# Mixture of experts: every token through every expert, or rows sorted by expert and gathered back

**Profiler page.** How to read it: one execution, slowest core, us unless ns; L and a number is a source line. 1 busy time by engine, 2 the same in 40 slices (tenths; PEclk the granted TensorE clock), 3 DMA queues, 4 the chain that set the end, 5 groups by cost and what they waited for, 6 DMA issues and landing times.

```text
span 1224.7 us, 13783 instructions
## 1 busy us (share of the span) xinstructions
PE 929.7 (76%) x3960; PEld 700.9 (57%) x3960; DVE 922.6 (75%) x1323; ACT 489.6 (40%) x911; POOL 528.2 (43%) x311
## 2 busy tenths in 40 slices
PE   4845549668689899577689899486789896677996
PEld 2434435256468685165477785165468683554885
DVE  2699996589999966689999965789789965322233
ACT  3534423544246434454345424454245421211442
POOL 1266540453457740533367730544257741001553
PEclk9855558778669999678679899678579997665999
DMA  5100101201023211101023211201023212000331
GB/s 193 36 35 35 52 1 35 70 35 61 18 70 121 77 45 54 70 35 61 18 78 127 73 36 55 85 18 61 18 72 119 86 35 91 21 1 9 117 109 42
DMA packets 38254, 72.61 MB, mean 59 GB/s; under 512 B 3871, under 2 KB 12712, under 8 KB 38174
## 3 DMA queue, kind: packets, MB, share of 16 engines
q1 hardware_dynamic: 38174, 71.65, 17.8%
HBM read 65.14 MB, written 2.30 MB: 55 GB/s over the span
## 4 chain that ended last, share of the span: by engine, by line
PE 45%; DVE 23%; issue 20%; POOL 6%; ACT 3%; DVEq 1%; POOLq 0%; DMA 0%; ACTq 0%; SPq 0%
PE ps L862 11%; DVE hs L1051 7%; PE ps L939 7%; PE ps L718 6%; PE ps L797 5%; POOL dbu L531 4%; DVE yacc L1103 4%; PE ps L836 3%; PE ps L791 2%; PE ps L825 2%; DVE work L1219 2%; PE ps L881 2%; PE ps L776 2%; DVE xn L1014 1%; POOL work L563 1%
## 5 line engine op out<-in xcount | busy, mean ns | idle before, releaser
L531 POOL TENSOR_TENSOR dbu<-v,bbc 128x1024 f32<-128x1024 f32 x128 | 308.9, 2418 | 257.3 <-DVE hs L1051 136.3
L1051 DVE TENSOR_TENSOR_SCAN hs<-ps,carry,dbu 128x512 f32<-128x512 f32 x256 | 313.3, 1266 | 10.1 <-ACT ps L627 8.2
L627 ACT ACTIVATE ps<-delta,neg_a 128x512 f32<-128x512 f32 x256 | 175.7, 692 | 300.5 <-DVE hs L1051 300.4
L718 PE MATMUL ps<-ident,hs 128*128 128x128 f32 x1024 | 189.1, 344 | 116.5 <-DVE yacc L1103 99.5
L718 PEld LDWEIGHTS ps<-ident,hs 128*128 128x128 f32 x1024 | 157.0, 180 | 150.0 <-DVE hs L1051 72.4
L1103 DVE SCALAR_TENSOR_TENSOR yacc<-ps,ctok,yacc 128x512 f32<-128x512 f32 x240 | 167.3, 737 | 1.2 <-PE ps L718 1.0
L555 POOL TENSOR_TENSOR w_lo<-w13s,w_hi 128x512 fp32r<-128x512 f32 x72 | 94.5, 1313 | 145.1 <-ACT w_hi L693 145.1
L939 PE MATMUL ps<-w2s,work 128*128 128x256 f32 x576 | 140.4, 388 | 0.3
L939 PEld LDWEIGHTS ps<-w2s,work 128*128 128x128 f32 x576 | 109.0, 196 | 15.9 <-DVE work L1225 1.5
L1219 DVE SCALAR_TENSOR_TENSOR work<-work 128x512 f32<-128x512 f32 x72 | 82.3, 1143 | 46.5 <-POOL work L563 45.6
L862 PE MATMUL ps<-x_hi,w_hi 128*128 128x512 f32 x288 | 107.9, 457 | 9.4 <-DVE work L1225 9.2
(11 more groups left out here) (159 smaller groups left out, 1243.0 us busy)
## 6 DMA issues: line engine op xcount, KB each, us to landing
w13s<-in_w SPq DMA_DIRECT2D x72, 256.0 KB, 2.9
bbc<-brow_dram SPq DMA_DIRECT2D x32, 512.0 KB, 4.0
w2s<-in_w SPq DMA_DIRECT2D x36, 256.0 KB, 2.7
cbc<-comb_dram SPq DMA_DIRECT2D x32, 256.0 KB, 3.5
work<-work SPq DMA_DIRECT2D x16, 256.0 KB, 2.3
xn<-in_x SPq DMA_DIRECT2D x5, 512.0 KB, 5.3
xt<-in_x SPq DMA_DIRECT2D x4, 512.0 KB, 3.6
rope<-in_rope_q SPq DMA_DIRECT2D x4, 512.0 KB, 4.2
```

The source lines that it names most:

```text
L531: pool.tensor_tensor(dbu[:, i % DRING, :, :], v[:, 2 * h:2 * h + 2, :], bbc[:, n // 2 % 2, n % 2, :].rearrange("p (o t) -> p o t", o=1) .t ...
L627: act.activation(ps[:, unit % 2, :], delta[:, q, :], ACT.Exp, scale=neg_a[:, q * NS + m:q * NS + m + 1]).then_inc(da_done.sem, 1)
L718: last = pe.transpose(ps[:, bank, t * P:(t + 1) * P], src(t), ident[:, :])
L1051: dve.tensor_tensor_scan(hs[:, m % 2, q, 0:TC], ps[:, unit % 2, :], dbu[:, n % DRING, q % 2, :], carry[:, m, q:q + 1], ALU.mult, ALU.add). ...
```

**Timings so far.**

| | us |
|---|---|
| median of three runs | 1231.9 |
| lowest, highest | 1226.89, 1233.89 |
| span of the profiled execution | 1224.7 |
| TensorE busy in it | 929.7 |
| VectorE busy | 922.6 |
| ScalarE busy | 489.6 |
| GpSimd busy | 528.2 |

**Task.**

```python
def _L0_ffn_ref(x, gate_w, w1, b1, w2, b2, w3, b3, sw1, sb1, sw2, sb2, sw3, sb3):
    # D_MODEL = INTER = 256, N_EXPERTS = 8, TOP_K = 2
    xt = x.reshape(-1, D)
    scores = jax.nn.softmax((xt @ gate_w.T).astype(jnp.float32), axis=-1)
    top_vals, top_idx = lax.top_k(scores, TOP_K)
    weights = (top_vals * ROUTE_SCALE).astype(x.dtype)
    combine = jnp.sum(jax.nn.one_hot(top_idx, N_EXPERTS, dtype=x.dtype) * weights[..., None], axis=1)
    def body(acc, p):
        W1, B1, W2, B2, W3, B3, c = p
        h = jax.nn.silu(xt @ W1 + B1) * (xt @ W3 + B3)
        return (acc + c[:, None] * (h @ W2 + B2), None)
    y, _ = lax.scan(body, jnp.zeros_like(xt), (w1, b1, w2, b2, w3, b3, combine.T))
    z = jax.nn.silu(xt @ sw1 + sb1) * (xt @ sw3 + sb3) @ sw2 + sb2
    return (y + z).reshape(Bx, Sx, D)
# x = layernorm(x + mixer(x)); x = layernorm(x + attention(x, ctx)); x = layernorm(x + ffn(x))
```

**Change tried.** Only the shared expert still sees all 512 tokens, in four units of 128 rows. For the others, VectorE and TensorE count the tokens of each expert and give each of the 1,024 chosen pairs (token, expert) a slot, such that every expert fills whole blocks of 128 slots; 15 blocks always suffice. GpSimd scatters the rows to those slots in DRAM (eight indirect transfers of 128 rows), SyncE reads each block back and loads the weights of the block's expert, whose number it reads into a register, and each of the 15 blocks is one unit. A unit multiplies rows by both first matrices at once in fp32 (two products of 512 columns and one that adds the biases), so that its result has to be turned by transposes ahead of the second product; its rows are stored to DRAM. GpSimd gathers them back (eight indirect transfers), and VectorE adds them, weighted, in the next body (the steps "fin"), where the norm and the store of the output now lie too. T_OUT moves from T_EXP + 20 to T_EXP + 23, and one more body stands ahead of the loop in the program. The weights are loaded as whole experts, up to 16 loads a chunk rather than 9. New setup fills bias rows and zeroes the slots in DRAM. Short declarations, semaphores and the setup are left out below.

```diff
-WRING, CRING = 2, 2
-HRING = 3
+W1RING, W2RING = 3, 4
+XRING = 3
 DRING = 3
+CONSTS = 7 + CHUNKS
+SLOTS = TC + TC + EXPERTS * P - P
+BLOCKS = SLOTS // P
+UNITS = NT + BLOCKS
+GAP = 2
...
-T_OUT = T_EXP + 2 * ALL + 2
+T_OUT = T_EXP + UNITS + GAP + 2
+T_FIN = 1
+def unit_at(t):
+    k = t - T_EXP
+    if 0 <= k < NT:
+        return k
+    k -= GAP
+    return k if NT <= k < UNITS else None
+def load_of(k):
+    return 0 if k < NT else k - NT + 1
+LOADS = BLOCKS + 1
+TURNS = []
+for _t in range(T_EXP, T_OUT + 1):
+    _x, _h = unit_at(_t + 1), unit_at(_t - 1)
+    _x = _x if _x is not None and _x >= NT else None
+    if _x is not None or _h is not None:
+        TURNS.append((_t, _x, _h))
+TURN_OF = {_h: _i for _i, (_t, _x, _h) in enumerate(TURNS) if _h is not None}
+TURN_X = {_x: _i for _i, (_t, _x, _h) in enumerate(TURNS) if _x is not None}
+TURN_AT = {_t: _i for _i, (_t, _x, _h) in enumerate(TURNS)}
...
-    steps += [("pre", 4), ("pre", 5), ("early", 1), ("pre", 6), ("late", 1), ("setup", 1)]
+    steps += [("pre", 4), ("fin", 0), ("pre", 5), ("early", 1), ("fin", 1), ("pre", 6), ("late", 1), ("setup", 1)]
...
+                    elif kind == "fin":
+                        if old:
+                            finish(i - 2, step)
...
-            with eng.Fori(1, CHUNKS, 1) as i:
+            body(0, True, False, False)
+            body(1, False, False, False)
+            with eng.Fori(2, CHUNKS, 1) as i:
                 body(i, False, False)
             body(CHUNKS, False, True)
+            finish(CHUNKS - 1, 0)
+            finish(CHUNKS - 1, 1)
...
+            def expert(j, w, l, parts):
+                if l == 0:
+                    return w[0:parts].rearrange("c p n -> p c n")
+                sp.sem_inc(loading.sem, 1)
+                e = sp.value_load(owners_i[0:1, l:l + 1], min_val=0, max_val=EXPERTS)
+                return w[bass.ds(e * parts, parts)].rearrange("c p n -> p c n")
+            def load_block(j, b):
+                if b >= XRING:
+                    sp.wait_ge(*turn_ps.at(j, TURN_X[NT + b - XRING] + 1))
+                sp.dma_start(xb[:, b % XRING, :], xs_dram[b * P:(b + 1) * P, :]).then_inc(xb_in[b % XRING].sem, 16)
+            def store_block(j, b):
+                sp.wait_ge(*ob_done.at(j, b + 1))
+                sp.dma_start(os_dram[b * P:(b + 1) * P, :], ob[:, b % 2, :]).then_inc(os_out[b % 2].sem, 16)
             def second(j, t, part):
                 if part != "late":
...
-                        load_comb(j, e)
-                c = t - T_EXP + 1 + HRING
-                if HRING <= c < 2 * ALL:
-                    load_half(j, c)
-                e, odd = divmod(t - T_EXP - 2, 2)
-                if 0 <= e < ALL and odd == 0:
-                    if 1 <= e and e + CRING < ALL:
-                        load_comb(j, e + CRING)
-                if 0 <= e < ALL and odd == 1 and e + WRING < ALL:
-                    load_second(j, e + WRING)
-                if t == T_OUT:
+                    load_first(j, 0)
+                    load_second(j, 0)
+                if t == T_TOP + 1:
+                    sp.wait_ge(*owners_done.at(j, 1))
...
-                    c = t - T_EXP + 1
-                    if 0 <= c < 2 * ALL:
-                        pool.wait_ge(*hi_done.at(j, c + 1))
-                        pool.tensor_tensor(w13_lo[:, c % HRING, :, :, :].bitcast(F32R), w13s[:, c % HRING, :, :, :],
-                                           w13_hi[:, c % HRING, :, :, :], ALU.subtract).then_inc(lo_done.sem, 1)
-                    c = t - T_EXP - 1
-                    if 2 <= c < 2 * ALL:
-                        g, ib = divmod(c - 2, 2)
-                        pool.wait_ge(*ga_done.at(j, c + 1))
-                        pool.wait_ge(*cbc_in[g % CRING].at(j, 16 * (g // CRING + 1)))
-                        pool.wait_ge(*gm_done.at(j, c - 1))
-                        pool.tensor_tensor(gac[:, ib, :], ga[:, ib, :], cbc[:, g % CRING, :], ALU.mult
-                                           ).then_inc(gac_done.sem, 1)
...
+            def send(j):
+                pool.wait_ge(*slot_done.at(j, 1))
+                pool.wait_ge(*x2_done.at(j, NT))
+                if is_first(j):
+                    pool.wait_ge(xs_zeroed.sem, 4 * 16)
+                for s in range(XRING):
+                    pool.wait_ge(*xb_in[s].at(j, 0))
+                pool.sem_inc(sending.sem, 1)
+                for s in range(2):
+                    for tile in range(NT):
+                        c = s * NT + tile
+                        pool.indirect_dma_start(out=xs_dram[:, :], out_offset=bass.IndirectOffsetOnAxis(
+                            ap=slot_i[:, c:c + 1], axis=0), in_=x2[:, tile, :], in_offset=None).then_inc(sent.sem, 16)
+            def fetch(j):
+                for s in range(2):
+                    pool.wait_ge(*os_out[s].at(j, 16 * len(range(s, BLOCKS, 2))))
+                pool.wait_ge(*fin_done.at(j, 0))
+                if is_first(j):
+                    pool.wait_ge(rows_split.sem, 5)
+                pool.sem_inc(fetching.sem, 1)
+                for s in range(2):
+                    for tile in range(NT):
+                        c = s * NT + tile
+                        pool.indirect_dma_start(out=gath[:, s, tile, :], out_offset=None, in_=os_dram[:, :],
+                                                in_offset=bass.IndirectOffsetOnAxis(ap=slot_i[:, c:c + 1], axis=0)
+                                                ).then_inc(fetched.sem, 16)
...
-                if 0 <= c < 2 * ALL:
-                    act.wait_ge(*w13_in[c % HRING].at(j, 16 * (c // HRING + 1)))
-                    act.wait_ge(*b_ps.at(j, max(0, c - HRING + 1)))
-                    act.activation(w13_hi[:, c % HRING, :, :, :].bitcast(F32R), w13s[:, c % HRING, :, :, :], ACT.Copy
-                                   ).then_inc(hi_done.sem, 1)
+                        act.activation(x1t[:, k, :], ps[:, 4 + k, :], ACT.Copy).then_inc(x2t_done.sem, 1)
+                k = unit_at(t - 3)
+                if k is not None and k >= NT:
+                    b = k - NT
+                    act.wait_ge(*o_ps.at(j, k + 1))
+                    if b >= 2:
+                        act.wait_ge(*os_out[b % 2].at(j, 16 * (b // 2)))
+                    act.activation(ob[:, b % 2, :], ps[:, 7, 0:DM], ACT.Copy).then_inc(ob_done.sem, 1)
...
-                if 0 <= c < 2 * ALL:
-                    ib = c % 2
-                    bias = half_b1[:, c:c + 1]
-                    act.wait_ge(*a_ps.at(j, c + 1))
-                    act.wait_ge(*gm_done.at(j, max(0, c - 1)))
-                    act.activation(ga[:, ib, :], ps[:, 4, :], ACT.Identity, scale=0.5, bias=bias
-                                   ).then_inc(ga_done.sem, 1)
-                    act.activation(th[:, ib, :], ps[:, 4, :], ACT.Tanh, scale=0.5, bias=bias
-                                   ).then_inc(th_done.sem, 1)
...
-                    pe.wait_ge(*hh_done.at(j, c - 1))
-                    gate_rows(j, c - 1, 1, b_ps)
-            def gate_rows(j, c, s, sig):
-                products(ps[:, 4 + s, :], lambda w, k: w[:, c % HRING, s, k, :], (w13_hi, w13_lo),
-                         lambda x, k: x[:, k, :], (x2_hi, x2_lo)).then_inc(sig.sem, 1)
-            def products(o, left, ls, right, rs):
...
+            def first_products(j, k):
+                l, o = load_of(k), ps[:, 5 + k % 2, :]
+                if k == 0:
+                    pe.wait_ge(*x2t_done.at(j, KD))
+                if k == 1:
+                    pe.wait_ge(*lg_done.at(j, 1))
+                if k >= 2:
+                    pe.wait_ge(*hb_done.at(j, k - 1))
+                if k == 0 or k >= NT:
+                    pe.wait_ge(*w13_in[l % W1RING].at(j, 16 * (l // W1RING + 1)))
+                if k >= NT:
+                    pe.wait_ge(*turn_done.at(j, TURN_X[k] + 1))
+                if k == NT:
+                    pe.wait_ge(*choose_done.at(j, 1))
+                for i in range(KD):
+                    rows_t = x1t[:, i, k * P:(k + 1) * P] if k < NT else tb[:, TURN_X[k] % 2, i * P:(i + 1) * P]
+                    pe.matmul(o, rows_t, w13s[:, l % W1RING, :, :, i, :].rearrange("p m s n -> p s m n"), start=(i == 0), stop=False)
+                pe.matmul(o, chosen(l), bias_rows[:, 0:2 * DM].bitcast(F32R), start=False, stop=True
+                          ).then_inc(ab_ps.sem, 1)
+            def chosen(l):
+                return choose[:, l:l + 1].to_broadcast([P, P]).bitcast(F32R)
+            def turn(j, i):
+                t, new, gone = TURNS[i]
+                if i:
+                    pe.wait_ge(*turn_done.at(j, i))
+                if new is not None:
+                    b = new - NT
+                    pe.wait_ge(*xb_in[b % XRING].at(j, 16 * (b // XRING + 1)))
                     for k in range(KD):
-                        last = pe.matmul(o, left(l, k).bitcast(F32R), right(r, k).bitcast(F32R),
```

(176 more changed lines are left out.)

372 lines of the change are left out of this document (207 added, 165 removed).

**After the run.** New time over old: 0.989, so faster.

The changed kernel took 1215.7 us (median, 1213.5 to 1218.1) against 1232.9 for the kernel before on the same chip: a ratio of 0.989, 95% interval 0.9852 to 0.9928 (the two medians alone give 0.986). That is a small gain of 1.1%, with an interval clear of 1. The forecast, 1243 us, was for a slower kernel, and its range took this time in.

A forecast was written before the change was run, and what follows sets the result against it. TensorE and VectorE were both taken to bind the steady bodies' expert stage, TensorE the last body. From 1231.9 us, -6 (steady bodies) + 4 (setup) + 13 (last body) gave about 1243 us, range 1208 to 1278.

The forecast's parts named there:

- what a steady body gains on balance: Three steady bodies, experts beside the scan: 13 us saved less 6 and 5 given back, net -2 us each, -6 us.
- Both TensorE and VectorE bind the scan stage: Steady body's expert stage beside the scan: VectorE busy 24.86 of 25 us, TensorE 24.77, so both bind it.
- A relief of 0.8 us a tick over 16 ticks, 13 us a body: Steady body's expert ticks: cheaper TensorE units and half-width VectorE operations save about 0.8 us a tick, 13 us per body.
- 11 us per body given back: Steady body: three more ticks behind the scan cost about 6 us; sort, eight scatters and eight gathers 5 us.
- The sort, inside those 11 us: Steady body: the sort shares a 5 us cost with eight scatters and eight gathers queued on GpSimd before the next norm.
- Setting up costs 4 us: Setup: preparing bias rows and zeroed slots adds 4 us.
- The last body loses 13 us: Last body: 19 units take 74 us against 79, but partly bare transfers and the combine add 15 to 20; net +13.
- The strongest way to the other side: Steady bodies: scan ticks 1.3 us shorter, gathers hidden under input products, 15 us saved each, about 1207 us; faster given 0.3.

**Why the prediction was wrong.**

The forecast was 1243 us, 11 more than the 1231.9 it started from; the kernel got faster, 1215.7 us against 1232.9. **The main cause** is the scan stage of the three bodies that run a mixer and experts side by side. VectorE bound the late ticks there, the ten ticks of experts that follow the sort in each body (busy 64.6 to 65.0 of some 66 us). In each tick it lost about 1 us in one operation with both operands in SBUF that GpSimd held up: 1652 ns on the mean of the second body, against 692 ns in the last body. In 27 of the thirty late ticks it began while GpSimd was in the mixer's own multiplication (128x1024, 2.4 us), and each time it ended 0.55 us behind that; in the other three it took 0.66 us. Both kernels have this multiplication. The change replaces the held operation by one of half the width with an operand in PSUM (395 ns, and 0.40 where it begins inside the multiplication). It also takes GpSimd's two operations per tick away and cuts TensorE's work, so that nothing else stops the tick at a longer length. Ten late ticks fell from 66 to 50 us in each body, 47.9 us in all; the three scans as a whole fell by 35.7 us.

That it is GpSimd, and not the shorter products or the width alone, is shown on the kernel before:

| made alone on the kernel before | time, us (1232.7 or 1234.3 beside it) | thirty late ticks, us (197.7) |
|---|---|---|
| one of three product terms left out | 1205.8 | 194.2 |
| VectorE's two operations at half the width | 1225.4 | 193.9 |
| GpSimd's two operations left out | 1201.6 | 169.7 |
| all three | 1161.6 | 149.9 |
| (the change itself) | 1215.7 | 149.8 |

With GpSimd's two operations left out, VectorE's began inside the mixer's multiplication in 3 of the thirty late ticks instead of 27. So in these ticks the two seem to do their harm by where they put it beside that multiplication, not by being met; that is read from the timelines, and no run moved the multiplication alone. With 34 multiplications per chunk put back on GpSimd in the changed kernel, the late ticks took back only 6.2 of the 47.9 us: where VectorE's operation has an operand in PSUM, GpSimd's load hardly lengthens the tick. No run moved the operand to PSUM alone.

The step that failed is what a steady body gains on balance. It was put at 2 us, a relief of 13 less 11 given back. The runs showed 11.6 us, a relief of 16.0 less 4.3 given back. Point by point:

- *Both TensorE and VectorE bind the scan stage.* Half wrong. With a term left out TensorE's busy time there fell by 9 of 60 us and the late ticks by 2%. The 24.77 of 25 us read for TensorE came from a stretch of 25 us; over 60 us it was 53.91, and VectorE 58.34. TensorE became the limit only when GpSimd's work was gone (59.54 of 60).
- *A relief of 0.8 us a tick over 16 ticks, 13 us a body.* It equals TensorE's saving (4.5 less 3.7 us), and TensorE did not bind. VectorE's pair of operations gave 1.6 us a tick, and over ten ticks: 16.0 us a body. That the two products lie near each other is luck. The operation had been priced by its mean over the whole kernel (1143 ns), which mixes the two stages, and the tick by one of 5.38 us where the mean late tick took 6.59.
- *11 us per body given back: 6 for more units behind the scan, 5 for sort and gathers.* This term was off by the larger amount: 4.3 us a body, 0.3 of it in the gaps between the scans and 4.0 inside the scans, ahead of the late ticks. In one gap the part up to the mixer's output product took 35.8 us instead of 32.2, so the extra units cost 3.6 us there; the part behind it took 42.1 instead of 45.4. In its last stretch TensorE's granted clock was 0.91 instead of 0.78: eight products of the step size took 3.7 us and not 6.0. So the gap stayed as it was by luck in part. The gathers cost it nothing, since their rows are used a body later. With combine, norm and store in their own body VectorE waited 18.7 us for the gathers and the kernel took 1266.4 us: the later output is worth 51 us, and without it the change would have made the kernel 2.6% slower.
- *The sort, inside those 11 us.* The seven ticks before the late ones hold it. In each body VectorE waits once for the mixer's multiplication, which had queued behind the eight scatters on GpSimd (2.98, 2.84 and 2.83 us). Yet these ticks changed by +2.8, +8.7 and -2.2 us. The rest goes with the granted clock; the second and third body, before and then after:

```profile
591.70:636.90 45.20, 36.31 (x154) 28.15 (x153) 42.85 (x77) 18.94 (x35) 19.54 (x12) 0.75 0.14 48
864.80:916.10 51.30, 42.97 (x152) 31.71 (x151) 41.05 (x78) 19.00 (x35) 19.74 (x12) 0.61 0.14 42
...
588.50:642.50 54.00, 45.11 (x163) 31.02 (x162) 42.06 (x90) 14.50 (x30) 21.89 (x16) 0.64 0.19 64
856.60:905.70 49.10, 38.50 (x163) 27.27 (x161) 42.00 (x90) 14.46 (x30) 21.82 (x16) 0.76 0.20 70
```

With all three reliefs on the kernel before and no sort at all, these ticks took 46.2 us in one body, at a clock of 0.71, and 51.2 in each of the others, at 0.59. So the sort costs about 3 us a body, and swings of this size come without it too. No run changed the clock alone.

- *Setting up costs 4 us.* It cost 9.0 us. VectorE does it right ahead of the first scan, eight narrow copies in 5.0 us and the bias rows in six operations of 3.1 us; it also gets to that point 3.7 us later than before, which was not followed, and wins 2.7 us back between the two:

```profile
57.54 5.01 DVE L1155 COPY gath<-vec 128x9 f32<-128x9 f32 x8
...
68.69 0.67 DVE L1190 CAST bias_rows<-ps 9x512 fp32r<-9x512 f32 x1
...
71.31 0.40 DVE L1195 TENSOR_TENSOR bias_rows<-gath,bias_rows 9x256 fp32r<-9x256 f32 x1
71.75 1.28 DVE L1251 TENSOR_TENSOR_SCAN hs<-ps,carry,dbu 128x512 f32<-128x512 f32 x1
```

- *The last body loses 13 us: units 5 us shorter than the halves, an end 15 to 20 longer.* Right: 12.6 us, of which -4.8 and +17.0. From the choice of the experts to their last product the units take 80.5 us, the halves took 85.3; in the 80.5 TensorE once waits 5.9 us for the scattered rows. What it loses is the end, 26.3 us from the last product on where there were 9.3: the last store, eight gathers issued one behind the other, their landing, and the combine.

```profile
1188.02 0.98 POOL L700 DMA_INDIRECT gath<-os_dram,slot_i  x1 [64.96 <-DMA os_dram<-work]
...
1196.84 0.95 POOL L700 DMA_INDIRECT gath<-os_dram,slot_i  x1 [0.30 <-issue]
1199.51 1.67 DVE L1438 SCALAR_TENSOR_TENSOR xa<-gath,wts,xa 128x256 f32<-128x256 f32 x4 [17.89 <-DMA gath<-os_dram,slot_i]
```

- *The strongest way to the other side* (a relief of 1.3 us in every scan tick, hidden gathers, 15 us a body, 1207 us) comes nearest to what happened: the gathers were hidden, and the late ticks, though not the others, got 1.6 us shorter; a body gained 11.6 us instead of 15, and the setup cost 5 us more than forecast. A faster kernel was given 3 chances in 10, though the row that spoke for it, an operation on SBUF alone that took 1.71 us in the very tick that was read, stood in the trace (there it had begun inside the subtraction that the change takes from GpSimd).

Measured in spans: 9.0 - 35.7 + 0.8 + 12.6 = -13.3 us, of 1224.7 (setup, the three scans, the gaps, the last body).

The Trainium skill, page "SBUF — State Buffer", section "Who interferes with whom", says that a VectorE instruction with two inputs in SBUF contends with a GpSimd instruction that reads SBUF, and that one with at most one such input, outside the 2-port modes, does not. This case agrees on both: 1652 ns against 692 for the first kind, and 0.39 us under GpSimd's 7.75 us of multiplications for the second, in the changed kernel with the load put back. The same page, section "SBUF: two separate sides", calls the shared pair "an exclusive lock, not a bandwidth split". The trace agrees: the held operation ended 0.55 us behind GpSimd's each time, and with half the width it still took 1637 ns in the late ticks.

What stays open: the changed kernel with the multiplications put back on GpSimd took 1241.1 us, and only 8.0 of its 22.6 us of added span lie in the scans. A lower granted clock in the last body is seen (0.69 against 0.88 over the same attention work, which took 34.0 us instead of 28.3), its cause is not known. So how much of the change's gain outside the scan stage is GpSimd's absence is not settled.

**What to carry to other kernels.**

Price an operation by its mean in the stage that the change touches; two stages' mean hid a factor of 2.4 here. When it is long, look in the timeline for the other engine's operation that it begins in: here it was one that the change left alone. In a stage where three engines are nearly full, find the one whose relief alone moves the ticks: here two of the three reliefs gave 2% each alone and all three 24% together. The round trip through DRAM with indirect transfers was cheap here only because its result is used a body later, and it is bare in the last body.

**What the runs showed of the hardware.**

- VectorE's operation on two SBUF operands took 1652 ns beside GpSimd at 512 columns, 1637 ns at 256 columns, and 0.66 to 0.69 us at 512 columns where it met none of GpSimd's work. Where it began inside GpSimd's multiplication it ended 0.55 us behind that at 512 columns and 0.28 us at 256.
- The same kind of operation with one operand in PSUM took 0.39 us beside GpSimd and 395 ns on the mean in the changed kernel's late ticks.
- An indirect transfer of 128 rows of 1 KB holds GpSimd for 0.96 to 0.98 us on the mean, scatter and gather alike, with 0.30 us between two; the eight gathers' rows could be used 2.7 us after the last issue began (1196.84 to 1199.51).
- With less work for TensorE a steady scan can get longer: with one term left out all three took 202 to 203 us, against 195.5 to 200.9 before. In the seven ticks before the late ones the granted clock was 0.58 in each body, against 0.61 to 0.75 before.
